# Loading x in two halves on two queues, and handling the first statistics and transposes tile by tile

**Profile.** One profiled execution on the slowest core, in us unless ns is written; L12 is line 12 of the kernel. 1 busy time (PEld: TensorE's weight loads), 2 busy tenths in 40 slices (PEclk: granted clock), 3 DMA queues, 4 the chain that ended last, 5 costly groups with the idle time before them and its releaser, 6 DMA issues.

```text
span 253.2 us, 5067 instructions; the slowest of 8 cores (252.5 to 253.2 us)
## 1 busy us (share of the span) xinstructions
PE 242.2 (96%) x1900; PEld 157.1 (62%) x1900; DVE 135.5 (54%) x455; ACT 129.2 (51%) x332; POOL 3.4 (1%) x15
## 2 busy tenths in 40 slices
PE   8899989999899989999999999999999999999995
PEld 7677667777666865364444445535686677558574
DVE  2337766757665395771553273223254897951461
ACT  2447797676774884753221432121428776551241
POOL 1000000000000000000000020000000000000000
PEclk9999999999999999999999999999999999999999
DMA  6999999940000007264999999899999935000000
GB/s 159 322 257 323 306 340 330 342 133 4 0 1 3 0 1 241 64 203 149 285 326 344 322 331 328 238 306 262 309 337 337 368 115 109 0 3 3 0 3 27
DMA packets 13796, 47.65 MB, mean 188 GB/s; under 512 B 1336, under 2 KB 6856, under 8 KB 12488
## 3 DMA queue, kind: packets, MB, share of 16 engines
q1 hardware_dynamic: 13480, 46.69, 58.2%
q10 hardware_dynamic: 288, 0.59, 0.9%
HBM read 47.11 MB, written 0.17 MB: 187 GB/s over the span
## 4 chain that ended last, share of the span: by engine, by line
PE 78%; DVE 10%; ACT 6%; issue 3%; DMA 2%; DVEq 0%; ACTq 0%
PE banks L1084 17%; PE banks L1110 8%; PE banks L537 4%; PE banks L1955 4%; PE banks L528 3%; PE banks L1932 3%; PE banks L1939 3%; PE banks L83 3%; PE banks L581 3%; ACT at_probs L595 3%; PE banks L1096 3%; PE banks L549 2%; DVE at_probs L618 2%; PE banks L559 2%; PE banks L1817 2%
## 5 line engine op out<-in xcount | busy, mean ns | idle before, releaser
L1084 PE MATMUL banks<-k_raw,l_kv 128*32 128x512 f32 x384 | 43.7, 595 | 0.0
L595 ACT ACTIVATE at_probs<-at_probs,at_nb 128x256 f32<-128x256 f32 (+1 forms) x64 | 28.4, 445 | 13.5 <-DVE at_nb L618 13.3
L1180 DVE TENSOR_TENSOR x_x_g<-x_x_r,banks 128x256 f32<-128x256 f32 x24 | 10.0, 420 | 35.3 <-ACT x_x_r L1155 35.3
L1084 PEld LDWEIGHTS banks<-k_raw,l_kv 128*32 128x32 f32 x384 | 11.3, 109 | 23.7 <-issue 23.6
L1155 ACT ACTIVATE x_x_r<-banks 128x256 f32<-128x256 f32 x24 | 9.1, 384 | 28.8 <-PE banks L1084 28.8
L1110 PE MATMUL banks<-k_raw,x_x_g_t 128*32 128x256 f32 x384 | 22.9, 379 | 0.0
L618 DVE CUSTOM_DVE_ANT_0 at_probs<-banks,k_small 128x256 f32<-128x256 f32 (+1 forms) x64 | 19.0, 353 | 5.8 <-PE banks L551 5.5
L1110 PEld LDWEIGHTS banks<-k_raw,x_x_g_t 128*32 128x32 f32 x384 | 12.4, 110 | 13.1 <-issue 6.9
L628 DVE TENSOR_SCALAR at_probs<-at_probs,at_ri 128x256 f32<-128x256 f32 (+1 forms) x64 | 16.1, 315 | 0.6
L1161 ACT ACTIVATE x_x_g_t<-banks 128x512 f32<-128x512 f32 x12 | 7.2, 597 | 17.6 <-PE banks L1096 17.6
L528 PE MATMUL banks<-at_hn_t,at_weights 128*128 128x256 f32 x64 | 15.3, 382 | 0.6 <-DVE at_pt_b L634 0.6
(11 more groups left out here) (339 smaller groups left out, 443.5 us busy)
## 6 DMA issues: line engine op xcount, KB each, us to landing
k_raw<-in_x_w SPq DMA_DIRECT2D x32, 768.0 KB, 10.1
k_raw<-in_x_w SPq DMA_DIRECT2D x7, 1088.0 KB, 17.6
at_weights<-in_wq_tiles SPq DMA_DIRECT2D x4, 512.0 KB, 11.8
at_weights<-in_wo_tiles SPq DMA_DIRECT2D x4, 512.0 KB, 11.8
k_in_raw<-in_in_w SPq DMA_DIRECT2D x1, 1344.0 KB, 7.5
k_in_raw<-in_in_w SPq DMA_DIRECT2D x1, 1160.0 KB, 13.4
hi_x_raw<-in_x_w SPq DMA_DIRECT2D x1, 1088.0 KB, 17.0
hi_s_delta<-in_delta SPq DMA_DIRECT2D x1, 1024.0 KB, 9.9
```

Source lines behind the costliest of these rows:

```text
L595: op = self.nc.scalar.activation(p, p, ACT.Exp, scale=-1.0, bias=self.nb[:, u % 2, n:n + 1], accum_out=self.rs[:, u % 2, n:n + 1])
L1084: mm = self.nc.tensor.matmul(self.ps_uv[u % 2][rows, :], self.buf["x"][:, c, first:first + Q1], self.raw(s)[:, c * 2 * FS0:(c + 1) * 2 * FS0],
L1180: self.nc.vector.tensor_tensor(self.buf["g"][:, u % 2], self.buf["r"][:, u % 2], self.ps_uv[u % 2][:, FS0:2 * FS0], ALU.mult).then_inc(sel ...
```

**Timings so far.**

| what | value |
|---|---|
| time, median of 3 runs | 255.6 us (255.35 to 255.65) |
| span of the profiled execution, slowest core | 253.2 us (cores: 252.5 to 253.2) |
| time of that execution itself | not recorded apart from the three runs above |
| PE, DVE, ACT busy | 96%, 54%, 51% of the span |
| chain that ended last | PE 78%, DVE 10%, ACT 6%, issue 3%, DMA 2% |
| granted TensorE clock, mean of a core | 0.999 to 1.000 |
| time in which x is awaited, in that chain | 3.93 us |

**Reference program.**

```python
x = L0_attn_x
xn = _layernorm(x, axis=-1)                      # (x - mean) / sqrt(var + 1e-5)
x = x + _L0_attn_ref(xn, ...) + _L0_ffn_ref(xn, ...)
xn = _layernorm(x, axis=-1)
x = x + _L1_attn_ref(xn, ...) + _L1_ffn_ref(xn, ...)
```

```python
h = x + attention(rmsnorm(x, ln1_w), wq, wk, wv, wo)   # x here is xn from above
# in attention: q, k, v = h @ wq, h @ wk, h @ wv
```

**Modification.** x is loaded as two DMAs of one token tile each, the first on the SyncE queue, the second on the ScalarE queue. The head of `small0` moves to the SyncE queue, between the first half of x and the weights. Each half has its own semaphore; the statistics of a tile wait for its own half. The aggregation is split from the statistics and still follows both. Each `hn` tile signals by itself, and the transposes run by token tile first, then by half of the features.

```diff
     def sync_program(sp):
-        sp.dma_start(x_res[:], io["x"]).then_inc(ld_x, 16)
+        sp.dma_start(x_res[:, 0], io["x"][:, 0]).then_inc(ld_x[0], 16)
+        sp.dma_start(k["small0"][:, 0:HEAD0], io["small0"][:, 0:HEAD0]).then_inc(ld_head, 16)
         for n, (name, g) in enumerate(order):
...
-        pe.wait_ge(ld_x, 16)
+        pe.wait_ge(ld_x[0], 16)
         keep_warm(nc, banks[:, 7], k["ones"], 3)
         pe.wait_ge(norm_x.counted, TT)
         keep_warm(nc, banks[:, 7], k["ones"], 2)
         pe.wait_ge(ld_head, 16)
-        pe.wait_ge(hn_made, 1)
-        for c in range(KH):
-            for t in range(TT):
+        for t in range(TT):
+            pe.wait_ge(hn_made, t + 1)
+            for c in range(KH):
                 mm = nc.tensor.transpose(banks[:, c, t * P:(t + 1) * P], hn[:, t, c * P:(c + 1) * P], ident)
-            mm.then_inc(hn_turned, 1)
+                if t == TT - 1:
+                    mm.then_inc(hn_turned, 1)
...
     def scalar_program(act):
-        act.dma_start(k["small0"][:, 0:HEAD0], io["small0"][:, 0:HEAD0]).then_inc(ld_head, 16)
+        act.dma_start(x_res[:, 1], io["x"][:, 1]).then_inc(ld_x[1], 16)
...
-        dve.wait_ge(ld_x, 16)
-        norm_x.dve_1(dve)
+        taken = []
+        for t in range(TT):
+            dve.wait_ge(ld_x[t], 16)
+            taken.append(chain.link(nc.vector.bn_stats(norm_x.stats[:, t], x_res[:, t])))
+        norm_x.dve_aggregate(dve, taken)
 
         dve.wait_ge(rooted2, 1)
         chain(dve, nc.vector.reciprocal(rstd2[:], std2[:]))
         for t in range(TT):
-            op = nc.vector.tensor_scalar(hn[:, t], x_res[:, t], norm_x.mean[:, t:t + 1], rstd2[:, t:t + 1], ALU.subtract, ALU.mult)
-        op.then_inc(hn_made, 1)
+            nc.vector.tensor_scalar(hn[:, t], x_res[:, t], norm_x.mean[:, t:t + 1], rstd2[:, t:t + 1], ALU.subtract, ALU.mult).then_inc(hn_made, 1)
```

More of the change, by code:

```diff
@@ L142, in dve_1, with dve_aggregate @@
         nc = self.nc
-        taken = [self.chain.link(nc.vector.bn_stats(self.stats[:, t], self.src[:, t])) for t in range(TT)]
+        self.dve_aggregate(dve, [self.chain.link(nc.vector.bn_stats(self.stats[:, t], self.src[:, t])) for t in range(TT)])
+    def dve_aggregate(self, dve, taken):
+        nc = self.nc
         for t in range(TT):
@@ L661, in attention_part @@
     ld = [sem(f"ld{i}") for i in range(NW)]
-    (ld_x, ld_head, ld_small, ld_in0, constants, xn_made, hn_made, x_turned, hn_turned, xn_taken, hn_taken, hn_taken2,
+    ld_x = [sem(f"ld_x{t}") for t in range(TT)]
+    (ld_head, ld_small, ld_in0, constants, xn_made, hn_made, x_turned, hn_turned, xn_taken, hn_taken, hn_taken2,
      k_made, k_took, v_made, v_took, h_made, t_made, t_turned, t_taken, t_his, t_los, added, spread) = (sem(s) for s in (
-        "ld_x", "ld_head", "ld_small", "ld_in0", "constants", "xn_made", "hn_made", "x_turned", "hn_turned", "xn_taken", "hn_taken", "hn_taken2",
+        "ld_head", "ld_small", "ld_in0", "constants", "xn_made", "hn_made", "x_turned", "hn_turned", "xn_taken", "hn_taken", "hn_taken2",
         "k_made", "k_took", "v_made", "v_took", "h_made", "t_made", "t_turned", "t_taken",
```

**Forecast.** The prediction took the serial chain of the first 8.3 us, from x's landing to the key products, as the bound. Gains of 0.2 + 0.1 + 0.1 = 0.4 us turn 255.6 into 255.2 us, range 254.6 to 255.8.

**Effect.** About level: a run takes 0.35% more time than it did.

The changed kernel is slower. Its median is 255.87 us against 255.42 us for the kernel before (20 executions of each); the ratio is 1.0035, with a 95% interval of 1.0021 to 1.0049. One execution of each, at 297 us, was disturbed, and such executions are left out of every ratio, mean and count in this document. The times fall into two groups: in 13 executions of the changed kernel every core keeps a mean granted clock of 0.998 or more, and they average 255.73 us; in the other 6 one or two cores have a mean clock of 0.992 or 0.993, and they average 257.35 us. The kernel before averages 255.35 us. The mean loss of 0.89 us is thus 0.38 us on average even where every clock held, plus 6/19 of a further 1.62 us, which is 0.51 us.

What follows compares the result with a forecast made beforehand.

Steps and rivals of the forecast that it cites:

- Landing of x: Start of the kernel: the halves land close together, and without the head's bytes beside them gain 0.1 to 0.3 us, taken as 0.2.
- Statistics tile by tile: After x lands: 0.1 us gain beyond the landing; a whole tile hidden only if the second half lands 0.4 us later.
- Transposes and the copy: Before the key products: transposes done up to 0.3 us sooner, but ScalarE's table load leaves at most 0.14, taken as 0.1.
- The key weights: Load before the key products: issued about 0.4 us later, landing at 7.5, still ahead of key products at about 7.9; nothing lost.
- My rival: Kernel start: x's second half lands late, later weights hold key products some tenths, 255.9 us; slower by over 0.2%: chance 0.12.

**Why the prediction was wrong.**

I forecast 255.2 us, a gain of 0.4 us; measured was a loss of 0.2 to 0.5% (ratio 1.0035, a mean of 0.89 us).

**The main cause.** With x split, the 512 KB of key weights land too late, and the key products, which every later instruction follows, wait for them. In the profiled execution their start moved from a median of 8.01 us to 8.70, and the span is that start plus 244.7 to 245.3 us on every core whose clock held. On the slowest such core the start moved from 8.32 to 8.84, and the executions whose clocks held are 0.38 us slower. With the changed loads alone, all steps as before, the kernel was as slow (1.0041); with the loads of before and only the steps changed it was not slower (0.9990). The rest of the mean loss, 0.51 us, comes on top, because the long idle wait sometimes makes the granted clock fall to 0.50. With three more products of a matrix of ones on TensorE just before the wait, as a filler, none of 12 executions had such a fall, and the ratio was 1.0020.

**Landing of x: right way, mis-sized.** From the head's bytes no longer running beside x I took 0.2 us of gain; the statistics started 0.81 us earlier by the median (3.47 against 4.28). I argued from fixed cost, and a half did land 2.4 to 3.4 us after issue where the whole had taken 2.9 to 3.9. Both halves came together, within 0.1 to 0.3 us of each other, as forecast.

**Statistics tile by tile: nothing.** I took 0.1 us for hiding one tile's statistics, though by my own condition that needed the second half 0.4 us behind the first. The halves landed closer than that, and the pair of statistics took 0.75 us before and after.

**Transposes and the copy.** I took 0.1 us for earlier transposes, with ScalarE's table load as the limit of the copy of hn_t. The table load was not the limit. TensorE's own products of ones were, on most cores: on core 0 they ran from 1.13 us without a gap until the transposes at 6.46, though hn was complete at 5.85, and the transposes of seven cores began 0.25 to 0.98 us after hn was complete. So of the 0.8 us that x gained only 0.27 reached the copy of hn_t (median 7.12 against 7.39). In the kernel with that filler, whose steps up to the copy are the same, it began at 6.78, so this share varies from one execution to the next.

**The key weights: the step that failed.** I had them land at 7.5 us, 0.4 later than on the core I looked at, because they are issued 0.4 us later behind the head (the 65 KB with the identity matrix, moved to their queue), and wrote that nothing is lost there, if narrowly. They landed at 8.1 to 9.3. I carried the time from issue to landing (5.9 us) over as a constant, and it became 6.4 to 7.6. I also read the margin off the one core that had the most of it. There the weights were 1.2 us ahead of the key products, but on two others 0.2 to 0.3, less than the 0.4 us that I let them slip. With the head alone moved, and the same later issue, they landed at a median of 7.8 us; the ratio was 1.0006 (0.9996 to 1.0016) and no execution had a low clock, so the later issue does not account for the loss by itself. With x in halves on one single queue, issued as late, the ratio was 1.0050. The flaw was to take for granted that the same bytes, loaded in more pieces, leave the next load's time unchanged. From 3.5 to 5 us DMA moved 109 GB/s on average instead of 192, but that is not shown to be the cause: with the loads of before put back it moved 242, and the weights landed later than in the kernel before (7.7 against 7.2 us). Why the split delays the weights stays open. My rival had this wait in it, but with the wrong trigger and size: x landing late, key products held for some tenths, 255.9 us.

The Trainium skill, "DMA: Bandwidth & Descriptors", section "Rules for kernel authors", says that spreading loads over several issuing engines gains no bandwidth, since all run on the same 16 DMA engines. This trace agrees: in the first 3.5 us DMA moved 101 GB/s with x on two queues and 104 with x on one. The Trainium skill, on the same page under "Latency and other measured facts", gives an HBM access 0.2 us on average and 2 us at high load. In the packet records a 2 KB packet typically takes 84 ns, but between 3.5 and 5 us single ones take 1 to 2.2 us, in the kernel before and after alike. These are stalls of that size, but no run here shows that HBM is where they arise, nor that the split makes them weigh more.

**The clock: left out altogether.** I had read a granted clock of 0.999 to 1.000 on every core and not asked what kept it there. Before the change TensorE multiplied a matrix of ones until the transposes, and its longest idle time from then to the end of the key products was 0.75 us. That this kept the clock up is argued; no run leaves those products out. The wait opened a gap of 2.0 to 2.3 us on cores 0 and 1, the clock went to 0.50, and the 16 instructions of the key products took 5.41 us instead of 3.69, which is 1.72 us. The gap's length does not settle it: core 3 of the same execution idled 2.46 us and kept 1.00. The Trainium skill's page "TensorE: Matmul & The Clock Gate", section "Part 1: The HAM clock gate", says that the gate has two levels only and that its timing runs free of the kernel, so that the same kernel meets it differently from run to run. This trace agrees on the levels, 0.50 and 1.00, and 6 of 19 executions hit, on different cores, fit the second point without proving it.

**What to carry to other kernels.**

When a change makes a wait shorter, look at what else the released instruction needs and when that lands, on every core: here hn_t was the last of two by 0.2 to 1.2 us, and once the key weights came later, what was won on hn_t counted for nothing. Do not carry a load's time from issue to landing over to another order or number of loads; here 5.7 to 6.2 us became 6.4 to 7.6. On eight cores the slowest sets the time, so a low clock on one core in nineteen was paid in a third of the executions; where a TensorE wait cannot be avoided, a few products that fill part of it are cheap.

**What the runs showed of the hardware that was not expected.**

- In the profiled executions, splitting a 256 KB load into two by token tile went with less moved by all queues in the first 5 us, 516 to 571 KB against 651 and 701 with the load whole in its place. Split by partition it was 433, and whole in 1 KB packets 443, with the next load issued at 2.00 and 1.50 us instead of 1.21.
- A 65 KB load, second on the ScalarE queue behind 128 KB, landed 5.4 to 7.1 us after issue; first on the queue it took 3.1 to 4.1 in the kernel before, and on the SyncE queue behind half of x 2.4 to 3.3.
- An idle TensorE of 2.0 to 2.3 us was followed by a granted clock of 0.50 for some 3 us on two cores of one execution, while 2.46 us on another core was not. It cost a core 1.7 us. Shorter gaps can do it too: with x split by partition core 0 idled 1.46 us before the key products, whose 16 instructions then took 5.26 us.
- Issuing a load took SyncE 0.40 us for x whole, 0.57 for each half split by partition and 0.70 for x padded, and in both the unchanged issue of the key weights behind it rose from 0.41 to 0.56 or 0.58 us.
